# Adaptive mixing and top-8 router: x turned by VectorE in 32x32 blocks, router product in eight array tiles, shares turned on TensorE

**Profile.** The page is one execution under the profiler, slowest core; times in us unless marked ns, Lnnn a source line. Parts: engine busy times, 40 slices in busy tenths (PEclk is TensorE's granted clock), DMA queues, the critical chain, the costliest instruction groups (busy, mean ns, idle before and its releaser), DMA issues.

```text
span 295.0 us, 5753 instructions
## 1 busy us (share of the span) xinstructions
PE 277.6 (94%) x2244; PEld 150.3 (51%) x2244; DVE 128.5 (44%) x583; ACT 169.0 (57%) x252; POOL 41.6 (14%) x59
## 2 busy tenths in 40 slices
PE   2898699999999999999999999999999999999793
PEld 1746564555545464645555555646555655554120
DVE  2442547254361808072452718081634527181800
ACT  3553636464747658474747467574747475672633
POOL 4003303030302012030303021020303030110000
PEclk9999999999999999999999999999999999999979
DMA  4999406688685958586886959585877845133535
GB/s 103 330 338 390 159 2 222 207 292 278 223 323 179 329 205 307 187 310 225 284 288 207 322 191 315 205 307 187 305 249 269 300 151 212 71 152 125 224 142 216
DMA packets 20011, 68.81 MB, mean 233 GB/s; under 512 B 2944, under 2 KB 3328, under 8 KB 19984
## 3 DMA queue, kind: packets, MB, share of 16 engines
q1 hardware_dynamic: 19824, 68.14, 65.2%
q0 software_dynamic: 160, 0.30, 0.3%
HBM read 34.87 MB, written 33.55 MB: 232 GB/s over the span
## 4 chain that ended last, share of the span: by engine, by line
PE 90%; DVE 2%; DMA 2%; ACT 2%; SPq 1%; issue 1%; DVEq 0%; ACTq 0%
PE out_ps L430 38%; PE xT_ps L385 21%; PE z_ps L395 20%; PE logit_ps L413 5%; PE out_ps L466 2%; DMA rb_sb<-n_L_ffn_router_bias_dram 2%; PE z_ps L402 1%; ACT xT_sb L212 1%; ACT out_sb L222 1%; DVE sharesT L373 1%; PE out_ps L436 1%; PE out_ps L434 1%; PE out_ps L432 1%; PE z_ps L457 0%; PE z_ps L471 0%
## 5 line engine op out<-in xcount | busy, mean ns | idle before, releaser
L430 PE MATMUL out_ps<-x_sb,aT_own 64*64 64x512 f32 x256 | 125.4, 609 | 2.5 <-DVE sharesT L373 1.9
L432 PE MATMUL out_ps<-experts_sb,sharesT 64*64 64x512 f32 x256 | 125.4, 609 | 0.0
L434 PE MATMUL out_ps<-experts_sb,sharesT 64*64 64x512 f32 x256 | 125.4, 609 | 0.0
L436 PE MATMUL out_ps<-x_sb,aT_own 64*64 64x512 f32 x256 | 125.4, 609 | 0.0
L222 ACT ACTIVATE out_sb<-out_ps,out_bias,w_sum 128x1024 f32<-128x1024 f32 x64 | 77.0, 1204 | 48.0 <-PE out_ps L436 47.9
L385 PEld LDWEIGHTS xT_ps<-ident,x_sb 128*128 128x128 f32 x512 | 56.4, 144 | 44.3 <-issue 43.1
L212 ACT ACTIVATE xT_sb<-xT_ps 128x512 f32<-128x512 f32 x128 | 69.5, 594 | 12.6 <-PE xT_ps L385 9.3
L385 PE MATMUL xT_ps<-ident,x_sb 128*128 128x128 f32 x512 | 71.4, 284 | 2.7 <-ACT xT_sb L212 1.7
L395 PE MATMUL z_ps<-xT_sb,rT_sb 128*64 128x256 f32 x512 | 58.8, 382 | 1.6 <-ACT xT_sb L212 1.6
L334 DVE TENSOR_TENSOR logits<-logit_ps,logit_bias 128x256 f32<-128x256 f32 x16 | 6.8, 425 | 114.8 <-PE logit_ps L413 114.8
L430 PEld LDWEIGHTS out_ps<-x_sb,aT_own 64*64 64x64 f32 x256 | 29.2, 133 | 53.7 <-issue 41.2
(11 more groups left out here) (71 smaller groups left out, 155.0 us busy)
## 6 DMA issues: line engine op xcount, KB each, us to landing
x_sb<-in_x_dram SPq DMA_DIRECT2D x64, 512.0 KB, 4.9
out_dram<-out_sb SPq DMA_DIRECT2D x64, 512.0 KB, 3.8
experts_sb<-n_L_ffn_expert_bias_dram SPq DMA_DIRECT2D x2, 256.0 KB, 13.1
w_rows<-in_L_cond_weight_dram POOLq DMA_DIRECT2D x2, 128.0 KB, 4.4
router_sb<-L_ffn_router_weight_dram SPq DMA_DIRECT2D x1, 256.0 KB, 6.1
w_sb<-in_L_cond_W_dram SPq DMA_DIRECT2D x2, 64.0 KB, 2.1
cond_sb<-in_cond_dram SPq DMA_DIRECT2D x1, 64.0 KB, 1.9
b_sb<-in_L_cond_b_dram SPq DMA_DIRECT2D x2, 0.5 KB, 2.3
```

Source lines behind the costliest of these rows:

```text
L430: nc.tensor.matmul(out_ps[j % 2][low, to_a], aT_own[low, parity, k, :], x_sb[low, s, to_a], start=first, stop=last)
L432: nc.tensor.matmul(out_ps[j % 2][low, to_b], sharesT[high, parity, k, :], experts_sb[high, to_b], start=first, stop=last)
L434: nc.tensor.matmul(out_ps[j % 2][high, to_a], sharesT[low, parity, k, :], experts_sb[low, to_a], start=first, stop=last)
L436: done = nc.tensor.matmul(out_ps[j % 2][high, to_b], aT_own[high, parity, k, :], x_sb[high, s, to_b], start=first, stop=last)
```

**Old kernel.**

| what | value |
|---|---|
| median of 3 runs | 298.39 us (295.09 to 298.92) |
| the profiled execution's own time, its span | 296.9 us, 295.0 us |
| TensorE products busy | 277.6 us (94%) |
| ScalarE busy | 169.0 us (57%) |
| VectorE busy | 128.5 us (44%) |
| GpSimd busy | 41.6 us (14%) |
| mean granted TensorE clock | 0.994 |
| moved by the DMA engines | 68.81 MB, mean 233 GB/s |

**Task.**

```python
h = gelu(embedding @ W0 + b0); h = gelu(h @ W1 + b1)
att = softmax(h @ W2 + b2)                       # 128 x 8
agg_w = einsum('bk,koi->boi', att, weight)       # 128 x 64 x 64
agg_b = att @ bias_k
y = einsum('boi,bih->boh', agg_w, x) + agg_b[:, :, None]
flat = y.reshape(8192, 1024)
logits = flat @ router_weight.T + router_bias    # 8192 x 64
scores = softmax(logits)
topk_w, topk_idx = top_k(scores, 8)
w_sum = topk_w.sum(-1)
w_dense = zeros(8192, 64).at[..., topk_idx].add(topk_w)
out = x + flat * w_sum + w_dense @ expert_bias
```

**Modification.**

- x is turned by VectorE: one stream transpose per tile turns each 32x32 block in place, straight from x_sb to xT_sb. TensorE's 512 transposes and ScalarE's 128 copies of them are gone; x has 24 slots instead of 16.
- The router product uses eight 32x64 array tiles: four row strips of 32 give four partial sums in four PSUM banks, two column halves take even and odd blocks. Per group that is 128 products of 128 columns instead of 16 of 256. Products with ident_pair (make_z) add the halves and turn the result back.
- The logits of a tile are two 64x64 products instead of one 128x96 product with a block-diagonal matrix; GpSimd no longer builds that matrix.
- The shares are turned by four TensorE transposes per group and a ScalarE copy, not by eight VectorE transposes.
- The mixing matrices of the first 16 tiles are made ahead of the others. Loads of small weights move to ScalarE's queue. The order of all engines' programs is new.

```diff
@@ scalar
-            def keep_xT(j):
-                for h in range(HH):
-                    act.wait_ge(xT_done, HH * j + h + 1)
-                    nc.scalar.activation(xT_sb[:, CU * h:CU * h + CU, P * (j % GT):P * (j % GT) + P],
-                                         xT_ps[h][:].rearrange("p (c t) -> p c t", c=CU), ACT.Copy).then_inc(xT_kept, 1)
+            def keep_zp(g):
+                act.wait_ge(zp_done, g + 1)
+                if g >= 1:
+                    act.wait_ge(z_done, g)
+                nc.scalar.activation(zp_sb[:].rearrange("p t (q r) -> p q t r", q=NQ),
+                                     p_ps[:].rearrange("p (q n) -> p q n", q=NQ)[:, :, 0:P].rearrange("p q (t r) -> p q t r", t=GT),
+                                     ACT.Copy).then_inc(zp_kept, 1)
@@ vector
+            def transpose_x(j):
+                g, t = j // GT, j % GT
+                if t == 0 and g >= 2:
+                    dve.wait_ge(zp_done, g - 1)
+                dve.wait_ge(x_loaded[j % SLOTS], 16 * (j // SLOTS + 1))
+                last = nc.vector.transpose(xT_sb[:, g % 2, :, t, :], x_sb[:, j % SLOTS, :].rearrange("p (c r) -> p c r", r=Q))
+                if t == GT - 1:
+                    last.then_inc(xT_ready, 1)
...
                                         ALU.subtract).then_inc(shifted_ready, 1)
+                if g + 2 < NG:
+                    transpose_x(GT * (g + 2))
                 dve.wait_ge(exp_ready, g + 1)
...
-                for row in range(0, P, Q):
-                    for col in range(0, NE, Q):
-                        half = C if row < C else 0
-                        last = nc.vector.transpose(sharesT[half + col:half + col + Q, parity, :, row % C:row % C + Q],
-                                                   shares[row:row + Q, :, col:col + Q])
-                last.then_inc(mix_ready, 1)
+                last.then_inc(aT_own_ready, 1)
+                if g + 2 < NG:
+                    for t in range(1, GT):
+                        transpose_x(GT * (g + 2) + t)
@@ tensor
+            def make_zp(g):
+                pe.wait_ge(xT_ready, g + 1)
                 if g >= 1:
                     pe.wait_ge(z_kept, g)
+                    pe.wait_ge(logits_kept, g)
+                if g >= 2:
+                    pe.wait_ge(sT_kept, g - 1)
+                for m in range(HB // 2):
+                    for q in range(NQ):
+                        for s in range(2):
+                            last = nc.tensor.matmul(p_ps[NE * s:NE * s + NE, BANK * q:BANK * q + P],
+                                                    rT4[Q * q:Q * q + Q, 2 * m + s, :],
+                                                    xT_sb[Q * q:Q * q + Q, g % 2, 2 * m + s, :, :].rearrange("p t r -> p (t r)"),
+                                                    start=(m == 0), stop=(m == HB // 2 - 1), tile_position=(Q * q, NE * s))
+                last.then_inc(zp_done, 1)
 
             def make_z(g):
+                pe.wait_ge(zp_kept, g + 1)
+                for t in range(GT):
+                    last = nc.tensor.matmul(z_ps[:, NE * t:NE * t + NE], zp_sb[:, t, :], ident_pair[:], start=True, stop=True)
                 last.then_inc(z_done, 1)
 
+            def make_sT(g):
+                pe.wait_ge(shares_ready, g + 1)
+                for t in range(GT):
+                    last = nc.tensor.transpose(sT_ps[:, P * t:P * t + P], shares[:, t:t + 2, :].rearrange("p t e -> p (t e)"), ident[:])
+                last.then_inc(sT_done, 1)
...
-            for g in range(1, NG + 2):
-                for k in range(GT):
-                    if g < NG:
-                        transpose_x(GT * g + k)
-                    if g <= NG and k == 0:
-                        make_z(g - 1)
-                    if g <= NG and k == 1:
-                        make_logits(g - 1)
-                    if g >= 2:
-                        if GT * (g - 2) + k >= 1:
-                            out_turn(GT * (g - 2) + k - 1, 1)
-                        out_turn(GT * (g - 2) + k, 0)
+            for g in range(2, NG + 2):
+                first = GT * (g - 2)
                 if g < NG:
-                    make_zT(g)
-            out_turn(NJ - 1, 1)
+                    make_zp(g)
+                for turn in range(2):
+                    for k in range(2):
+                        out_turn(first + k, turn)
+                if g < NG:
+                    make_z(g)
+                    make_sT(g - 1)
+                for k in range(2, GT):
+                    out_turn(first + k, 0)
+                if g < NG:
+                    make_logits(g)
+                if g == NG:
+                    make_sT(g - 1)
+                for k in range(2, GT):
+                    out_turn(first + k, 1)
```

More of the change, by code:

```diff
@@ L11 @@
 Q = 32
+NQ = P // Q
 B, C, H = 128, 64, 1024
@@ L20 @@
 NG = NJ // GT
+HB = H // Q
 HC = H // P
@@ L23 @@
 HH = H // BANK
-CU = BANK // P
 OS = 8
 GS = C // OS
-SLOTS = 4 * GT
-LN = 96
-STEPS = 10
+SLOTS = 6 * GT
+EARLY = 4 * GT
+STEPS = 7
 def adaln_ffn_kernel(nc, x, cond, w0, b0, w1, b1, w2, b2, weight, bias_k, router, router_bias, expert_bias, out):
@@ L60, in adaln_ffn_kernel @@
         kept = sb("kept", [P, GT, NE])
-        shares = sb("shares", [P, GT, NE])
+        shares = sb("shares", [P, GT + 1, NE])
         row_max = sb("row_max", [P, GT])
@@ L147, in _ @@
             sp.dma_start(b0_sb[:], b0.unsqueeze(1)).then_inc(net_loaded[0], 16)
[L148 to L155, removed]
+            sp.dma_start(router_sb, router).then_inc(router_loaded, 16)
+            for j in range(2 * GT):
                 load_x(j)
@@ L193, in _ @@
                 if g >= 1:
[L194 to L200, removed]
+                    pool.wait_ge(logits_kept, g)
                 pool.tensor_tensor(logit_bias[:], ab_all[:, tiles].unsqueeze(2).to_broadcast([P, GT, NE]),
@@ new lines, in keep_z, with keep_sT @@
+            def keep_z(g):
+                act.wait_ge(z_done, g + 1)
+                if g >= 1:
+                    act.wait_ge(logits_done, g)
+                nc.scalar.activation(z_sb[:], z_ps.rearrange("p (t e) -> p t e", t=GT), ACT.Copy).then_inc(z_kept, 1)
+            def keep_sT(g):
+                act.wait_ge(sT_done, g + 1)
+                if g >= 2:
+                    act.wait_ge(out_done, GT * (g - 1))
+                nc.scalar.activation(sT_sb[:, g % 2], sT_ps.rearrange("p (t n) -> p t n", t=GT), ACT.Copy).then_inc(sT_kept, 1)
@@ L215, in keep_out, with exponentials @@
+            def exponentials(g):
+                act.wait_ge(shifted_ready, g + 1)
+                if g >= 1:
+                    act.wait_ge(chain, STEPS * g)
+                nc.scalar.activation(expd[:], shifted[:], ACT.Exp).then_inc(exp_ready, 1)
             def keep_out(j):
                 g, k = j // GT, j % GT
-                if g >= 1:
-                    act.wait_ge(stored[k], 16 * g)
                 if k == 0:
                     act.wait_ge(out_bias_ready, g + 1)
+                if j >= GT:
+                    act.wait_ge(stored[k], 16 * g)
@@ L221, in keep_out @@
                 act.wait_ge(out_done, j + 1)
[L222 to L228, removed]
@@ L272, in _ @@
-            keep_out(NJ - 1)
+            for h in range(2):
+                act.wait_ge(rT4_done, h + 1)
+                nc.scalar.activation(rT4[:].rearrange("p (c b) e -> p b c e", b=NQ)[:, 2 * h:2 * h + 2],
+                                     p_ps[:, 2 * BANK * h:2 * BANK * (h + 1)].rearrange("p (b c e) -> p b c e", b=2, c=HC),
+                                     ACT.Copy).then_inc(rT4_kept, 1)
+            act.wait_ge(net_pe, 5)
+            for p in range(PAIR):
+                rows = slice(C * p, C * p + C)
+                nc.scalar.activation(attT_sb[rows, :], attT_ps[rows].rearrange("r (j p) -> r p j", p=PAIR)[:, p, :],
+                                     ACT.Copy).then_inc(attT_kept, 1)
@@ new lines, in _ @@
+            act.wait_ge(small_done, 1)
+            nc.scalar.activation(r_sum[:], r_sum_ps, ACT.Copy).then_inc(small_kept, 1)
+            act.wait_ge(small_done, 2)
+            nc.scalar.activation(ab_all[:], ab_ps, ACT.Copy).then_inc(small_kept, 1)
+            for h in range(HH):
+                act.wait_ge(early_done, h + 1)
+                nc.scalar.activation(aT_all[:, 0:EARLY, :].rearrange("p j (a s) -> p s a j", s=GS)[:, GS // HH * h:GS // HH * (h + 1)],
+                                     out_ps[1][:, BANK * h:BANK * (h + 1)].rearrange("p (s a j) -> p s a j", s=GS // HH, a=OS),
+                                     ACT.Copy).then_inc(early_kept, 1)
@@ new lines, in _ @@
+            keep_zp(0)
+            keep_z(0)
+            for s in range(GS):
+                act.wait_ge(late_done, s + 1)
+                nc.scalar.activation(aT_all[:, EARLY:NJ, :].rearrange("p j (a s) -> p a j s", s=GS)[:, :, :, s],
```

(189 more changed lines are left out.)

149 lines of the change are left out of this document (67 added, 82 removed).

**Effect.** Slower: a run takes 7.2% more time than it did.

The changed kernel takes 319.29 us (median of 4 runs, 317.02 to 321.51) against 298.44 us: 1.072 times as long (95% interval 1.061 to 1.084). The profiled execution has a span of 316.5 us; that of before has 295.0.

The account below looks back on a forecast made before the run. TensorE was taken to bound the steady stretch: a group falls from 16.29 us to likeliest 13.4, 2.9 saved, 41 us over fourteen groups, and the start gains several more. From 298.44 us this gave 248 us, range 236 to 274.

Parts of the forecast that it names:

- TensorE bounds the steady stretch, and its turning of x, 4.08 us a group, goes away: In the steady stretch a group of four tiles takes 16.29 us on TensorE; the change takes 4.08 off it.
- Eight array tiles overlap, 0.11 to 0.15 us a round of 128 columns: Router product: eight tiles of 128 columns overlap, 0.11 to 0.15 us a round; 32 rounds take 3.5 to 4.7 us.
- VectorE's turning stays off the path, rather 1.2 than 2.4 us a tile: VectorE's turning of x takes 2.4 us a tile at most, 1.2 if part is fixed, and stays off the path.
- Fourteen groups save 41 us: In the steady stretch each group saves 2.9 us of TensorE's 16.29; fourteen groups save 41 us.
- The strongest way to the other side is that the small loads and products don't overlap, some 430 us: Router product: loads and products don't overlap, 256 pairs take 16.6 us, a group 26, the kernel about 430; slower 0.10.
- Transfers come close, some waits for stores are likely: Transfers of 68.14 MB fill the engines for 192 us, 12 us a group, close beneath TensorE; some store waits likely.
- The start gains several us: At the kernel's start x is turned while TensorE is still idle, which should gain several us more.

**Why the prediction was wrong.**

The main cause: TensorE ran out of instructions in every router product. 512 instructions per group (128 products of two passes, each with its load) are used up in 4.2 us, and they arrive in packets of 256 that start 3.3 us apart at best. Over a whole group the supply would do: 696 instructions are 2.7 packets, an estimate of 9 us at that pace, in the 13.3 us of TensorE's work; it falls short in the burst. TensorE waited 40.3 us for instructions before the router product, and after six of these waits the clock fell to its lower level. With half the instructions for as many columns the waits were gone and the kernel took 250.55 us; with all the instructions and half the columns it took 319.5 us, the same as the changed kernel's 319.29.

- "TensorE bounds the steady stretch, and its turning of x, 4.08 us a group, goes away": right of its work. TensorE's work per group fell from 16.29 to 13.3 us at the full clock; 13.4 was forecast (the forecast's terms add up to 12.6 to 13.8, 0.1 less than the bounds that it gives).
- "Eight array tiles overlap, 0.11 to 0.15 us a round of 128 columns": right. 128 products, sixteen rounds of eight, took 2.08 us, 0.13 a round. The Trainium skill, "TensorEngine Tiling (Array Packing)", section Key Properties, says that different tiles can load weights and multiply in parallel, and the trace agrees with this 0.13 us.
- "VectorE's turning stays off the path, rather 1.2 than 2.4 us a tile": right, 1.22 us; VectorE was busy 9.6 of the 13.3 us.
- "Fourteen groups save 41 us": the step that failed. It took TensorE's work for its time. Thirteen groups, from 52.91 to 278.11 us, took 225.2 us: 13 x 13.3 = 173 of work at the full clock, 36 without work, and 16 of longer work. Of the 16, 13 stand in the six groups with a lower granted clock and 3 in groups at the full clock, most of it where a wait cut an output round apart and left its tiles out of step. The sum had no term for bringing instructions in, although the change takes TensorE from 276 instructions a group to 696. The page of before has the row for it: 18 packets on the instruction queue, about one per group, and the trace has no wait of TensorE on instructions at that pace.
- "The strongest way to the other side is that the small loads and products don't overlap, some 430 us": the right place, the router product, and the wrong mechanism. They overlap; it was their number that counted, in the supply and not in the array.
- "Transfers come close, some waits for stores are likely": not what happened. With half the instructions the DMA engines were 0.95 busy and TensorE did not pause. What the transfers did was to delay the instruction packets: without the later loads of x the waits before the router product were 24.5 instead of 40.3 us.
- "The start gains several us": wrong in sign. The first output product began at 58.17 us instead of 41.66, and the rest took 258.3 us instead of 253.3; 16.5 and 5.0 make up the 21.5 of the two spans. In the start lie a wait of 3.83 us for instructions, 10 us at the lower clock (30.2 to 40.5) and the products of the late mixing matrices, 7.95 us (the kernel before has 7.36 us of such products in its start). Even with half the instructions, and no wait for them, the first output began at 50.51 us, so some 9 of the 16.5 us are not the supply's but the new start's; which of its parts costs them was not tried and stays open. That the 250.55 us of that run lie so near the forecast 248 is partly chance: that kernel leaves out half of the router sum, its groups were shorter (12.78 us, with router products of 256 columns) and its start longer than forecast.

**What to carry to other kernels.**

When a change cuts a product into smaller ones, count the instructions of the burst beside the columns: on this kernel 256 of them need 3.3 us at least to arrive, and took up to 7 beside loads of x. The row of the instruction queue gives the packets, TensorE's instructions divided by them their size, and a wait of an engine on "issue" (on nothing that the profile shows) in the middle of a run of equal instructions is the sign. Longer products promise most (250.55 us here, but with half of the router sum left out; a product that computes the whole sum so was not run). Spreading the same instructions took the waits from 43 to 13 us and gave some back in changes of tile shape (298.0 us, no better than the kernel before).

**What was not expected of the hardware.**

- Instructions come by the same DMA engines as the data, in packets of 16 KB that took 0.9 to 1.4 us as a rule, and TensorE went on 1.3 to 1.6 us after one had landed, in all 18 waits before the router product. TensorE had about one packet ahead: one that started at 192.01 us, in the middle of a product that had begun at 190.94, was waited for at 192.99. The Trainium skill, "Runtime: NRT & Kernel Launch", section Instruction fetch mechanics, states blocks of 16 KiB with 256 instructions, which the 256 a packet here agree with; it also calls the cost of a block's boundary mostly hidden, and here the measurement decides: 40.3 us were not hidden.
- Eight more changes between 32x64 and 64x64 array tiles in a group went with 1.2 us more work, 0.15 us each. The Trainium skill, "TensorEngine Tiling (Array Packing)", section Key Properties, says that a change of tiling mode drains TensorE; the run with the instructions spread agrees that it costs, with that number.
- A wait can cost more than its length: after the one of 5.21 us the next six output rounds ran at 1.2 GHz, 0.85 us or more each instead of 0.43, and that group's busy time was 16.6 instead of 13.3 us.
